# A graph network in one kernel: the fourth message of the edge stage is summed over components ahead of the scatter, on three engines

**Trace summary.** The page is one execution under the profiler, slowest core; times in us unless marked ns, Lnnn a source line. Parts: engine busy times, 40 slices in busy tenths (PEclk is TensorE's granted clock), DMA queues, the critical chain, the costliest instruction groups (busy, mean ns, idle before and its releaser), DMA issues. The chain is left out here.

```text
span 1132.9 us, 23007 instructions
## 1 busy us (share of the span) xinstructions
PE 1058.1 (93%) x7149; PEld 756.3 (67%) x7181; DVE 689.1 (61%) x1739; ACT 455.6 (40%) x1139; POOL 429.4 (38%) x347
## 2 busy tenths in 40 slices
PE   4999979889999999999949999999999989999998
PEld 2444457768787887887736767776777846954883
DVE  8759879845215125124267888888888748714753
ACT  3010049823123023023035666666666416712650
POOL 5777777024172271280026554565455000000000
PEclk9999989989999999999968999999999989999999
DMA  8010000022032032120036666666556120000000
GB/s 283 10 47 9 9 10 8 1 112 75 1 111 74 3 108 74 37 74 0 1 88 182 177 185 177 169 177 165 152 156 157 28 75 1 1 1 0 2 1 37
DMA packets 66716, 84.29 MB, mean 74 GB/s; under 512 B 37937, under 2 KB 41073, under 8 KB 66418
## 3 DMA queue, kind: packets, MB, share of 16 engines
q1 hardware_dynamic: 51058, 44.43, 12.8%
q0 software_dynamic: 15616, 39.34, 12.8%
HBM read 78.29 MB, written 5.44 MB: 74 GB/s over the span
## 5 line engine op out<-in xcount | busy, mean ns | idle before, releaser
L1177 PEld LDWEIGHTS bank<-msg,ohy 128*64 128x64 f32 x1440 | 156.2, 138 | 52.3 <-issue 52.3
L1068 POOL DMA_INDIRECT shared<-xup_dram,rb x144 | 137.1, 952 | 126.4 <-DVE msg L1369 54.3
L1177 PE MATMUL bank<-msg,ohy 128*64 128x128 f32 x1440 | 182.0, 278 | 2.4 <-issue 2.1
L1180 PE MATMUL bank<-msg,ohy 128*64 128x128 f32 x1440 | 182.1, 278 | 0.0
L1271 ACT ACTIVATE ohy<-oh,rb 128x64 f32<-128x64 f32 x576 | 148.4, 335 | 27.0 <-DVE oh L1355 16.9
L1180 PEld LDWEIGHTS bank<-msg,ohy 128*64 128x64 f32 x1440 | 156.2, 138 | 0.0
L294 POOL DMA_INDIRECT records<-rec,pos_i x128 | 136.6, 1068 | 40.7 <-issue 39.7
L1369 DVE TENSOR_TENSOR msg<-bank,shared 128x768 f32<-128x768 f32 x144 | 135.9, 944 | 0.0
L336 PE MATMUL bank<-ohs,ohd 128*128 128x512 bf16 x480 | 110.9, 383 | 4.9 <-DVE ohs L529 3.2
L336 PEld LDWEIGHTS bank<-ohs,ohd 128*128 128x128 bf16 x512 | 50.4, 99 | 65.6 <-DVE ohs L529 4.8
L172 POOL TENSOR_SCALAR wA_hi<-stage 128x2048 fp32r<-128x2048 f32 x7 | 13.4, 1914 | 167.1 <-PE bank L736 167.1
(11 more groups left out here) (277 smaller groups left out, 2249.6 us busy)
## 6 DMA issues: line engine op xcount, KB each, us to landing
w_sb<-in_L_gnn_W_dram SPq DMA_DIRECT2D x12, 512.0 KB
stage<-in_L_gnn_Wq_dram SPq DMA_DIRECT2D x4, 1024.0 KB, 5.1
stage<-in_L_gnn_Wk_dram SPq DMA_DIRECT2D x4, 1024.0 KB
stage<-in_L_gnn_Wv_dram SPq DMA_DIRECT2D x4, 1024.0 KB, 5.1
stage<-in_L_gnn_Wskip_dram SPq DMA_DIRECT2D x4, 1024.0 KB
stage<-in_L_gnn_Wlin_dram SPq DMA_DIRECT2D x4, 1024.0 KB, 5.2
shared<-xup_dram,rb POOLq DMA_INDIRECT x144, 3.7
records<-rec,pos_i POOLq DMA_INDIRECT x128
```

What stands on the lines that cost most here:

```text
L1068: pool.indirect_dma_start(sg[:, i, :], None, xup_dram.ap()[:, :], bass.IndirectOffsetOnAxis(ap=rb[:, b, i, R_SRC:R_SRC + 1].bitcast(I32), ...
L1177: pe.matmul(bank[0:GW, col * MUL:(col + 1) * MUL], rows[:, y, :], m[:, blk, :], start=(k == 0 and n in (0, 4)), stop=(k == FT - 1 and n >= ...
L1180: mm = pe.matmul(bank[GW:P, col * MUL:(col + 1) * MUL], rows[:, y, :], m[:, blk, :], start=(k == 0 and n == 0), stop=(k == FT - 1 and n == ...
```

**Starting point.**

- median of three runs: 1134.22 us
- the profiled execution: time, span: 1134.61 us, 1132.9 us
- TensorE matmul busy over the span: 1058.1 us (93%)
- TensorE weight loads, VectorE: 756.3 us (67%), 689.1 us (61%)
- ScalarE, GpSimd: 455.6 us (40%), 429.4 us (38%)
- from 700 to 800 us, inside the edge loop: TensorE 100.0, VectorE 83.6, ScalarE 66.0, GpSimd 53.4 us
- from 930 to 1133 us, the attention layer and the end: TensorE 193.6, VectorE 111.9, ScalarE 86.7, GpSimd 0.0 us

**Reference program.**

```python
# third layer: s0, s1 are the gathered features of the sender, y0, y1 the edge's attributes (1 and 3)
w1, w2, w3, w4 = jnp.split(mlp(edge_feats), 4, axis=-1)          # 128 columns each
p1 = w1 * s0 * y0
p2 = (w2 * s0)[:, :, None] * y1[:, None, :]
p3 = w3[:, :, None] * s1 * y0[:, None, :]
p4 = w4 * jnp.einsum('eum,em->eu', s1, y1) / SQRT3               # the fourth message
msg0 = segment_sum(concatenate([p1, p4], -1), receiver)
msg1 = segment_sum(concatenate([p2, p3], 1), receiver)
out = lin_irreps(msg0, msg1, W_out0, W_out1) / 10
# fourth layer, twice, per head, over edges and self loops (an edge can occur more than once)
e = leaky_relu(a_src[src] + a_dst[dst], 0.2)
e = exp(e - segment_max(e, dst)[dst])
alpha = e / (segment_sum(e, dst)[dst] + 1e-16)
out = segment_sum(alpha[:, :, None] * h[src], dst) + bias
```

**Patch.** The three components of the fourth message are now summed before the scatter: ScalarE scales the first by its attribute, GpSimd scales the second and adds the first, VectorE scales the third and adds the sum, then multiplies by the weight. Six pieces of messages are left, scattered by four matmuls below and four above in one bank, with the plain one-hot matrix for the fourth message; a fifth column block of the accumulator, its bank and the ninth group of transposes are gone. In the attention layer the edge counts go into the mask as logarithms, the scores carry the opposite sign, the sum of the exponentials is taken by ScalarE, and the scaled identity and the copy of the turned matrix change places between VectorE and ScalarE.

```diff
-            NBLK = 8
+            NBLK = 6
+            DOTB = 4
+            AHEAD = 4
-            oh = t2("oh", [P, 2, UT, GW])
+            oh = t2("oh", [P, 4, UT, GW])
...
+                    def second_term(p, b, i):
+                        pool.tensor_scalar(dot2[:, i % DOTB, :], sg[:, i, 2 * MUL:3 * MUL], rb[:, b, i, R_Y + 2:R_Y + 3],
+                                           None, ALU.mult).then_inc(s_prod, 1)
+                    def add_first(p, b, i):
+                        pool.wait_ge(s_dot1, p * PT + i + 1)
+                        pool.wait_ge(s_prod, p * PT + i + 1)
+                        pool.sem_inc(s_gate, 1)
+                        pool.tensor_tensor(dot2[:, i % DOTB, :], dot2[:, i % DOTB, :], dot1[:, i % DOTB, :], ALU.add)\
+                            .then_inc(s_dot2, 1)
                     def pair(p, turn, b):
                         for i in range(PT):
                             pool.wait_ge(s_msg, p * PT + i + 1)
+                            ahead = (p, b, i + 3) if i + 3 < PT else (p + 1, 1 - b, i + 3 - PT)
+                            pool.wait_ge(s_sg[ahead[2]], ahead[0] * 16 + 16)
+                            second_term(*ahead)
                             gather(turn, 1 - b, i)
+                            add_first(*ahead)
                             if i == 4:
                                 low_h3(p + 1, 1 - b)
...
                     for i in range(PT):
                         gather(0, 0, i)
+                    for i in range(3):
+                        pool.wait_ge(s_sg[i], 16)
+                        second_term(0, 0, i)
+                    for i in range(3):
+                        add_first(0, 0, i)
                     pair(0, 0, 0)
...
-                        for n in range(5):
...
+                        main, plain = ps[i // FT % 2], oh[:, 2 * b + i // UT, i % UT, :]
+                        upper_ = ((rows[:, 1, :], 4), (rows[:, 2, :], 4), (rows[:, 3, :], 4), (plain, 5))
+                        for n in range(4):
+                            cols = slice(n * MUL, (n + 1) * MUL)
+                            pe.matmul(main[0:GW, cols], rows[:, 0, :], m[:, n, :],
+                                      start=(k == 0 and n == 0), stop=(k == FT - 1 and n == 3), skip_group_check=True)
+                            hot, blk = upper_[n]
+                            mm = pe.matmul(main[GW:P, cols], hot, m[:, blk, :],
+                                           start=(k == 0 and n == 0), stop=(k == FT - 1 and n == 3), skip_group_check=True)
...
-                    for n in range(9):
+                    for n in range(8):
...
+                    def first_term(p, b, i):
+                        act.wait_ge(s_sg[i], p * 16 + 16)
+                        if not isinstance(p, int) or p * PT + i >= DOTB:
+                            act.wait_ge(s_dot2, p * PT + i - DOTB + 1)
+                        act.activation(dot1[:, i % DOTB, :], sg[:, i, MUL:2 * MUL], ACT.Copy,
+                                       scale=rb[:, b, i, R_Y + 1:R_Y + 2]).then_inc(s_dot1, 1)
...
+                        dve.wait_ge(s_dot2, p * PT + i + 1)
-                        dve.tensor_tensor(out_[:, 0:2, :], w[:, 0:2 * MUL].rearrange("p (a v) -> p a v", a=2),
+                        dve.scalar_tensor_tensor(dot3[:, i % 2, :], feat[:, 3 * MUL:4 * MUL], rb[:, b, i, R_Y + 3:R_Y + 4],
+                                                 dot2[:, i % DOTB, :], ALU.mult, ALU.add).then_inc(s_dot3, 1)
+                        dve.tensor_tensor(out_[:, 0:NBLK - 1:4, :], w[:, 0:2 * MUL].rearrange("p (a v) -> p a v", a=2),
                                           feat[:, None, 0:MUL].to_broadcast([P, 2, MUL]), ALU.mult)
-                        dve.tensor_tensor(out_[:, 2:, :].rearrange("p (a m) v -> p a m v", a=2),
-                                          w[:, 2 * MUL:].rearrange("p (a v) -> p a v", a=2)[:, :, None, :].to_broadcast([P, 2, 3, MUL]),
-                                          feat[:, MUL:].rearrange("p (m v) -> p m v", m=3)[:, None, :, :].to_broadcast([P, 2, 3, MUL]),
-                                          ALU.mult).then_inc(s_msg, 1)
+                        dve.tensor_tensor(out_[:, 1:4, :], w[:, None, 2 * MUL:3 * MUL].to_broadcast([P, 3, MUL]),
+                                          feat[:, MUL:].rearrange("p (m v) -> p m v", m=3), ALU.mult)
+                        dve.wait_ge(s_dot3, p * PT + i + 1)
+                        dve.tensor_tensor(out_[:, 5, :], w[:, 3 * MUL:], dot3[:, i % 2, :], ALU.mult).then_inc(s_msg, 1)
...
-                        t = acc[0:GW, bass.ds(base + 4 * MUL, MUL)]
-                        dve.tensor_tensor(t, ps[EXTRA_BANK][0:GW, 0:MUL], t, ALU.add).then_inc(s_flx, 1)
...
                 def exp(t, c):
-                    act.activation(e3[:, c % 2, :], lm3[:, c % 2, :], ACT.Exp, bias=nm3[:, c:c + 1]).then_inc(q["e"], 1)
+                    act.activation(e3[:, c % 2, :], lm3[:, c % 2, :], ACT.Exp, bias=mx3[:, c:c + 1], scale=-1.0,
+                                   accum_out=dn3[:, c:c + 1]).then_inc(q["e"], 1)
...
-                heads(act, j, ((exp, 0), (turned, 2), (output, 4), (plus, -2)),
+                heads(act, j, ((exp, 0), (normal, 1), (output, 4), (plus, -2)),
...
-                heads(dve, j, ((leaky, -1), (weigh, 1), (masked, -1), (inverted, 1), (negated, -1), (normal, 1), (diagonal, -4)),
+                heads(dve, j, ((summed, 1), (leaky, -1), (inverted, 1), (masked, -1), (turned, 2), (diagonal, -4)),
...
+                    act.activation(count[:, :, :], count[:, :, :], ACT.Ln).then_inc(q["ln"], 1)
```

More of the change, by code:

```diff
@@ L36 @@
 assert NU == 2 * PAIRS and NF * FUNIT == NU * UNIT
-ACC_W = 640
+ACC_W = 512
 R_EF, R_LO, R_Y, R_SRC, R_DST, REC = 0, 8, 16, 20, 21, 24
@@ L108, in graph_kernel @@
         s_xbeta, s_xlast, s_h1v = sem("s_xbeta"), sem("s_xlast"), sem("s_h1v")
-        s_gate_dve, s_gate_pool, s_gate_sp = sem("s_gate_dve"), sem("s_gate_pool"), sem("s_gate_sp")
+        s_gate_dve, s_gate = sem("s_gate_dve"), sem("s_gate")
         def psum4(b):
@@ L155, in stage_load @@
             sp.wait_ge(s_split, i * 5 + job + (5, 3, 4, 4, 4)[job])
-            sp.sem_inc(s_gate_sp, 1)
+            sp.sem_inc(s_gate, 1)
             if job < 4:
@@ L173, in split_weights @@
             pool.wait_ge(s_wh, i * 5 + job + 1)
-            pool.sem_inc(s_gate_pool, 1)
+            pool.sem_inc(s_gate, 1)
             pool.tensor_tensor(w[1][:, :, :], stage[:, half, :, :], w[0][:, :, :].bitcast(F32), ALU.subtract)\
@@ L947, in graph_kernel @@
             FT = FUNIT // P
-            MLP_BANK, EXTRA_BANK, W_BANK = 7, 2, 3
+            MLP_BANK, W_BANK = 7, 3
+            DOTB = 4
+            AHEAD = 4
             wmA = t2("wmA", [EFR, P])
@@ L957, in graph_kernel @@
             ra = t2("ra", [P, 2, PT, R_Y - R_EF])
-            shared = t2("shared", [P, 9 * N])
+            shared = t2("shared", [P, 8 * N])
             efT = t2("efT", [EFR, UNIT], F32R)
@@ L963, in graph_kernel @@
             h3 = [t2(f"h3{part}", [P, 2, UNIT], F32R) for part in ("_hi", "_lo")]
-            oh = t2("oh", [P, 2, UT, GW])
+            oh = t2("oh", [P, 4, UT, GW])
+            dot1 = t2("dot1", [P, DOTB, MUL])
+            dot2 = t2("dot2", [P, DOTB, MUL])
+            dot3 = t2("dot3", [P, 2, MUL])
             ohy = t2("ohy", [P, OHB, 4, GW])
@@ L986, in graph_kernel @@
                 sem(n) for n in ("s_ln1a", "s_ln1ar", "s_ln1b", "s_ln1br", "s_ln2", "s_ln2r"))
-            s_w4, s_gate_pe, s_o2c, s_flx = (sem(n) for n in ("s_w4", "s_gate_pe", "s_o2c", "s_flx"))
+            s_w4, s_gate_pe, s_o2c = (sem(n) for n in ("s_w4", "s_gate_pe", "s_o2c"))
+            s_dot1, s_dot2, s_dot3, s_prod = (sem(n) for n in ("s_dot1", "s_dot2", "s_dot3", "s_prod"))
             STEPS, COPIES = 4, 5
@@ L1102, in _ @@
                         pair(j * 2 + 2, j + 1, 0)
+                    for i in range(3, PT):
+                        pool.wait_ge(s_msg, (PAIRS - 1) * PT + i - 2)
+                        pool.wait_ge(s_sg[i], 16 * PAIRS)
+                        second_term(PAIRS - 1, 1, i)
+                        add_first(PAIRS - 1, 1, i)
                     for i in range(PT):
@@ L1158, in weights, with scatter @@
                         mm.then_inc(s_w, 2)
-                    def scatter(p, i):
+                    def scatter(p, b, i):
                         unit, k = p * (PT // FT) + i // FT, i % FT
@@ L1168, in scatter @@
                         rows, m = ohy[:, i % OHB, :, :], msg[:, i % MSGB, :, :]
-                        main, extra = ps[i // FT % 2], ps[EXTRA_BANK]
-                        lower = ((main, 0, 0, 0), (main, 1, 0, 2), (main, 2, 0, 3), (main, 3, 0, 4), (extra, 0, 1, 5))
-                        upper_ = ((main, 0, 1, 1), (main, 1, 2, 1), (main, 2, 3, 1), (main, 3, 2, 6), (main, 3, 3, 7))
-                        for n in range(5):
[L1173 to L1181, removed]
```

(79 more changed lines are left out.)

28 lines of the change are left out of this document (11 added, 17 removed).

**Forecast.** The prediction took GpSimd to bound the edge loop: 1134 us before, plus 8 for its pairs, plus 6 at the start, minus 3 at the edge stage's end and in attention, gave 1145 us, range 1117 to 1164.

**After the run.** The edit cost 8.6% of the run time.

The change made the kernel slower: 1231.08 us median (1229.85 to 1235.87, three runs) against 1134.22 us, a ratio of 1.086 with a 95% interval of 1.080 to 1.092. The profiled execution spans 1229.4 us, 96.5 us more than the 1132.9 us before.

What follows compares the result with a forecast made beforehand.

Steps and rivals of the forecast that it cites:

- GpSimd would become the limit of the edge loop: Edge loop: GpSimd at 17.05 us a pair against TensorE's earlier 16.6 us, about 8 us more over 17 pairs.
- a GpSimd step put at 1.95 us: Edge loop, GpSimd per block: 0.29 scaling, 0.95 gather, 0.44 addition and 0.27 gaps, together 1.95 us.
- the pace was taken as the larger of two loads: Edge loop, per pair: GpSimd's 17.05 us was set against TensorE's pace, and the larger taken as limit.
- The first message: Start of edge loop: first additions stand behind all eight gathers, about 6 us later.
- The end of the span: End of edge stage loses a ninth transposed piece, attention moves work between ScalarE and VectorE: together 3 us back.
- VectorE as even: Edge loop, VectorE: wide product traded for four short operations and one flush less, about even.
- the strongest way to the other side: Edge loop: GpSimd stays under 14.9 us a pair, TensorE remains the limit, 1108 us; faster by over 0.5% had 0.31.

**Why the prediction was wrong.**

The forecast was 1145 us (1117 to 1164), slower because GpSimd would become the limit of the edge loop. The measured time is 1231.08 us. Direction and engine were right, the size was not.

**The main cause.** GpSimd's in-order queue, given a scaling and an addition per block, sets the pace of the edge loop: with both left out, and the waits of ScalarE and VectorE for them with it, the kernel took 1125.4 us, 105.7 us less. It does so in two ways. The queue's work is now 19.5 us a pair of eight blocks, against the 16.6 us at which TensorE ran before: 17 x 2.9 = 49 us. And the added operations lengthened a closed chain of waits from 16.6 us or less to 22.2 us a pair, 2.7 us over the work: 17 x 2.7 = 46 us. Together 95 us, and the loop, from the first to the last message, grew by 93 us (293.7 to 386.7). The trace after the change fits the second part: GpSimd waits 42.0 us for records between 610 and 990 us. A run in which only the order in GpSimd's queue was changed, so that the chain no longer held it, had a loop of 347.1 us: 53.4 of the 93 us are left there, and 39.6 us are gone.

**The step that failed first: a GpSimd step put at 1.95 us.** It measured 2.27 us. A step is a gather, an addition and a scaling, one of each per block. The scaling was taken as 0.29 us from the one scaling of 128 columns in the trace before, on 32 partitions by a constant, and measured 0.62 us; the gather took 1.02 us behind a scaling, not 0.95; the addition 0.47 where the forecast had 0.44; the gaps were smaller than assumed (0.27 us put, some 0.16 us left). Eight steps and the low part are 19.4 us by these figures where the forecast had 17.05. That is 2.4 us a pair, 40 us in 17 pairs. With a constant factor the scaling still took 0.55 us, so the operand was not the larger part of the error; what was stays open.

**The step that failed second: the pace was taken as the larger of two loads.** The forecast saw that the records hold up the first gather and, behind it, an addition, but gave this no price. Followed around, it is a loop: records, five GpSimd steps, the low part of h3 (what rounding the small network's third layer leaves over; TensorE's weights need it), the next weights, the last two scatters, the next records. At 2.27 us a step it takes 21.7 us in the pair that was followed (628.99 to 650.71 us after the change), and GpSimd waits 2.5 us in it. That the order and not the work costs this was shown twice: with the low part put ahead of the fifth step and nothing else changed, the kernel took 1193.4 us; with the gather's row numbers loaded a pair earlier, 1192.6 us. In the middle of the loop GpSimd runs without a wait for records in both, at some 19.5 us a pair. The trace before had a hint: GpSimd, busy 121 of 220 us in the loop, still waited 23.8 us for records, so this chain may already have been close to TensorE's pace.

**A knock-on that was not forecast.** In the chain TensorE idles 3.3 us a pair; after it TensorE's granted clock, as a share of 2.4 GHz, is 0.57 for 4 us in the pair that was followed (0.50 and 0.51 in the next two, 663 to 667 and 685.3 to 689.3 us), and the two scatters that the next records wait for start their steps 0.21 us apart, where it was 0.11 before. The run with the low part earlier has a granted clock of 1.00 over two whole pairs and gained 37.7 us, where the estimate from the chain's links, with no word on the clock, gave 27. How much of the 46 us the clock makes was not separated.

**What was right.** The first message came 8.0 us later (6 forecast), as the first additions stand behind eight gathers. The end of the span gave 4.5 us back (3 forecast): the attention layer, from the first addition to the counts to the end, went from 220.1 to 218.1 us, and the shorter end of the edge stage gave the rest. The logarithm of the counts is hidden: VectorE waits 4.3 us for it, and after that still 1.1 us for the first product, which ScalarE hands on.

**VectorE as even was a little off.** The forecast took VectorE's four short operations and one flush less as about even with its wide product. In the kernel without GpSimd's part VectorE was busy 153.9 of 170 us, against 141.0 before. That kernel gained only 0.8% on the one before, though TensorE had 1.7 us a pair less to do. So the strongest way to the other side, 1108 us with TensorE as the limit, was not reached even with nothing added to GpSimd's queue; the low part still stood behind the fifth gather there, and TensorE waited 11.2 of 170 us for it.

The Trainium skill, in "GPSIMD Engine Reference", section "Engine selection", advises VectorE for elementwise work on a tile and calls GpSimd about half as fast with two inputs and roughly at line rate with one. The trace agrees with the advice: VectorE does a scaling and an addition of 128 x 128 in one instruction of 0.35 us, GpSimd needs 0.62 and 0.47 us for the two. It does not bear out the line rate at this size, where the operation with one input is the slower of the two. At 2048 columns the one with one input is the faster, as in these groups of the trace before:

```profile
L175 POOL TENSOR_TENSOR wA_lo<-stage,wA_hi 128x2048 fp32r<-128x2048 f32 x7 | 32.3, 4618 | 1.3 <-POOL wA_hi L172 1.3
...
L172 POOL TENSOR_SCALAR wA_hi<-stage 128x2048 fp32r<-128x2048 f32 x7 | 13.4, 1914 | 167.1 <-PE bank L736 167.1
```

**What to carry to other kernels.**

Before giving an engine more work, write down its whole queue for one round with durations of the same shape, partitions and operand kind, and count what else sits in that queue: here the gathers and one small operation that TensorE needed. Then follow every loop that passes through the queue, since an in-order queue adds its steps to each chain that crosses it, and here the pace was that of the longest loop, not of the largest load. An engine's share of the span (38% for GpSimd) says little on this; in the loop it was busy 121 of 220 us before the change.

**What the runs showed of the hardware beyond that.**

GpSimd's small operations did not go by columns alone: 128 columns on 128 partitions took 0.62 us (scaling by a value per partition), 0.55 us (by a constant) and 0.47 us (addition of two tiles), while the subtraction over four times the columns took 1.27 us, 2.7 times the addition. A gather of 128 rows kept GpSimd 0.95 us behind another gather, 0.97 us behind an addition and 1.02 us behind a scaling.

VectorE's scaling and addition in one instruction took 0.35 us, but 1.24 us in 16 of the 18 pairs, each time when it started while GpSimd made the low part; it then ended some 0.16 us behind that. One of them, after the change:

```profile
639.51 1.28 POOL L1080 TENSOR_TENSOR h_lo<-hC,h_hi 128x512 fp32r<-128x512 f32 x1
639.71 1.24 DVE L1404 SCALAR_TENSOR_TENSOR dot<-shared,rb,dot 128x128 f32<-128x128 f32 x1 [0.56 <-POOL dot L1093]
...
641.68 0.27 DVE L1411 TENSOR_TENSOR msg<-bank,dot 128x128 f32<-128x128 f32 x1
...
644.04 0.42 PE L1206 MATMUL bank<-msg,ohy 128*64 128x128 f32 x1
```

It did not hold the chain: the message was ready at 641.95 us, and its scatter began at 644.04 us.

In the pair from 628.99 to 650.71 us TensorE's granted clock was 1.00 while it idled for 3.3 us and 0.57 in the 4 us after that; from 690 to 860 us it was 0.88, where it was 1.00 before the change.
